# The join of two branches: from a stage of its own to the drain of the local transformer

### What is the reference?

```python
xn = _layernorm(x)
# branch A ends with:          return ctx @ out_w.T + out_b
# a layer of branch B:         x = attn_layer(shift_tokens(x), ...) + x
#                              x = ffn_layer(shift_tokens(x), ...) + x
x = x + attn_A(xn) + ffn_B(xn)
```

### What was edited?

`join` is gone. Its tiles are allocated in `local_transformer`, its three loads are issued in the prologue of that block, and its work is inserted at turn 49 and at the start of turn 50 of the drain. VectorE now makes two passes for each block of 512 tokens: the first adds projection, bias and input in one instruction, the second adds the stream of branch B. The output is stored from `x_again`. The exp table's warm-up is made only in turns that still have a tile.

```diff
-def local_transformer(nc, ctx, A, M):
+def local_transformer(nc, ctx, A, M, out):
...
+        def joining(u):
+            return isinstance(u, int) and u == GROUPS_B + 1
...
 # SyncE, prologue
                     weights_mlp(0)
+                    for t, a in ((x0, "x_t"), (w_a, "a_wo"), (b_a, "a_bo")):
+                        sp.dma_start(t[:], A[a]).then_inc(s_ld, 16)
...
 # SyncE, end
                 sp.wait_ge(s_wf, 64 * DEPTH)
+                for g in range(G):
+                    sp.wait_ge(s_ja, 2 * g + 2)
+                    sp.dma_start(out[:, BANK * g:BANK * (g + 1)], col(x0, g)).then_inc(s_out, 16)
+                sp.wait_ge(s_out, 16 * G)
...
 # TensorE
+                def join_turn():
+                    pe.wait_ge(s_qn, 2 * ALL + 2)
+                    for g in range(G):
+                        for t in range(4 * g, 4 * g + 4):
+                            mm = nc.tensor.transpose(ps[:, P * t:P * (t + 1)], M["ctx"][:, t, :], M["ident"][:])
+                        mm.then_inc(s_jt, 1)
+
+                def join_project(g):
+                    if g == 0:
+                        pe.wait_ge(s_ld, 48)
+                    pe.wait_ge(s_je, g + 1)
+                    nc.tensor.matmul(col(ps, g), w_a[:], col(ctx_a_t, g), start=True, stop=True).then_inc(s_jy, 1)
...
                             if three is not None:
                                 down(three)
+                            if joining(u):
+                                join_turn()
+                                join_project(0)
                         else:
...
                                 rstd_by_token(two)
+                            if joining(u):
+                                join_project(1)
+                                join_project(2)
...
                                 gate_up(two, c)
+                            if joining(u):
+                                join_project(3)
...
 # ScalarE
-                        if d == 0 and behind(u, 3) is not None:
+                        if d == 0 and behind(u, 3) is not None and exists(u, 0):
                             nc.scalar.activation(warm[:], M["eps"][:], ACT.Exp)
...
+                        if d % 2 == 0 and joining(u):
+                            for g in range(G):
+                                act.wait_ge(s_jt, g + 1)
+                                nc.scalar.activation(col(ctx_a_t, g), col(ps, g), ACT.Identity).then_inc(s_je, 1)
...
 # VectorE
+                def join_projected(g):
+                    dve.wait_ge(s_ld, 48)
+                    dve.wait_ge(s_jy, g + 1)
+                    V.scalar_tensor_tensor(out=col(x0, g), in0=col(ps, g), scalar=b_a[:], in1=col(x0, g),
+                                           op0=ALU.add, op1=ALU.add).then_inc(s_ja, 1)
+
+                def join_local(g):
+                    b, at = g * BANK // T, g * BANK % T
+                    dve.wait_ge(s_fo, GROUPS_L + GROUPS_B - GROUPS_L + (g + 1) * BANK // GROUP)
+                    dve.wait_ge(s_ja, 2 * g + 1)
+                    V.tensor_tensor(col(x0, g), col(x0, g), xa[:, b, 1 + at:1 + at + BANK], ALU.add).then_inc(s_ja, 1)
...
                             hidden(three, 2)
+                            if joining(u - 1):
+                                join_projected(3)
...
                             mlp_added(three)
+                            if isinstance(u, int) and joining(u - 1):
+                                join_local(3)
...
                             dve.sem_inc(M["passed"], 1)
+                            if joining(u):
+                                for g in range(2):
+                                    join_projected(g)
+                                    join_local(g)
...
                             hidden(two, 0)
+                            if joining(u):
+                                join_projected(2)
+                                join_local(2)
                             hidden(two, 1)
...
-def join(nc, A, M, out):
...
-            local_transformer(nc, own, A, M)
-        join(nc, A, M, out)
+            local_transformer(nc, own, A, M, out)
```

More of the change, by code:

```diff
@@ L952, in local_transformer @@
         hid = sb("hidden", [P, 3, GROUP])
+        x0, w_a, b_a = sb("x_again", [P, TOK]), sb("w_out_a", [P, P]), sb("b_out_a", [P, 1])
+        ctx_a_t = sb("ctx_a_t", [P, TOK])
+        col = lambda t, g: t[:, BANK * g:BANK * (g + 1)]
+        s_ld = sem("join_loads")
+        s_jt = sem("join_turned")
+        s_je = sem("join_turned_out")
+        s_jy = sem("join_projected")
+        s_ja = sem("join_added")
+        s_out = sem("join_stores")
         s_fix = M["b_constants"]
```

### What does the profiler show before the change?

The page is one execution under the profiler, slowest core; times in us unless marked ns, Lnnn a source line. Parts: engine busy times, 40 slices in busy tenths (PEclk is TensorE's granted clock), DMA queues, the critical chain, the costliest instruction groups (busy, mean ns, idle before and its releaser), DMA issues. The chain is left out here.

```text
span 3596.0 us, 109691 instructions
## 1 busy us (share of the span) xinstructions
PE 2803.5 (78%) x41202; PEld 1925.8 (54%) x41203; DVE 2917.4 (81%) x5798; ACT 2977.3 (83%) x5825; POOL 805.5 (22%) x574
## 2 busy tenths in 40 slices
PE   5276666666666666667999999999999999999986
PEld 3144444444444444454666666666666666666664
DVE  5899999999999999977677777777777777777773
ACT  3999999999999999956787878777877778787874
POOL 0000000000000000004434343434344434434440
PEclk7555555555555555569999999999999999999998
DMA  0000000000000000102222222222222222222221
GB/s 23 6 8 8 8 8 7 6 7 7 7 8 8 8 8 8 38 17 57 55 55 72 62 55 69 59 60 56 73 55 58 70 59 65 50 74 53 65 49 36
DMA packets 93508, 134.37 MB, mean 37 GB/s; under 512 B 32512, under 2 KB 34688, under 8 KB 92928
## 3 DMA queue, kind: packets, MB, share of 16 engines
q1 hardware_dynamic: 93312, 131.89, 15.0%
HBM read 20.62 MB, written 1.05 MB: 6 GB/s over the span
## 5 line engine op out<-in xcount | busy, mean ns | idle before, releaser
L371 PE MATMUL ps<-q_stack,k_stack 72*128 72x128 bf16 x2048 | 417.7, 292 | 293.2 <-ACT exps_t_a L438 290.2
L423 ACT ACTIVATE junk_act<-scores,points 128x1024 bf16<-128x1024 f32 x512 | 582.2, 1147 | 34.7 <-DVE points L500 34.7
L371 PEld LDWEIGHTS ps<-q_stack,k_stack 72*128 72x128 bf16 x2048 | 278.2, 137 | 382.1 <-issue 367.7
L1505 ACT ACTIVATE exps_b<-ps,less_max,rnorm_q_scaled 128x64 f32<-128x64 f32 x1536 | 465.6, 443 | 19.2 <-DVE less_max L1667 17.9
L1184 POOL TENSOR_TENSOR k_cos<-k_normed,rotary_scaled 128x1024 f32<-128x1024 f32 x96 | 226.4, 2358 | 897.8 <-PE ps L1267 679.2
L373 PE MATMUL ps<-minus_ident,drops 128*128 128x128 bf16 x2048 | 423.9, 295 | 0.0
L358 PE MATMUL ps<-k_stack,q_stack 72*128 72x512 bf16 x512 | 232.4, 573 | 225.8 <-DVE scores L470 206.2
L1248 PE MATMUL ps<-w_qkv,x_tile 128*128 128x512 f32 x768 | 385.0, 605 | 14.2 <-DVE k_normed L1654 7.1
L657 POOL COPY v_head<-v_a 128x64 f32<-128x64 f32 x32 | 7.6, 238 | 1506.5 <-PE ps L386 1479.6
L470 DVE TENSOR_SCALAR_CACHE_REDUCE scores<-ps 128x1024 f32<-128x1024 f32 x256 | 309.8, 1218 | 37.6 <-PE ps L358 36.5
L438 ACT ACTIVATE exps_t_a<-ps 128x512 f32<-128x512 f32 x512 | 280.0, 593 | 38.9 <-PE ps L373 38.9
(11 more groups left out here) (208 smaller groups left out, 6498.2 us busy)
## 6 DMA issues: line engine op xcount, KB each, us to landing
v_windows<-v_tok SPq DMA_DIRECT2D x1536, 64.0 KB
w_qkv<-b_wqkv SPq DMA_DIRECT2D x18, 512.0 KB, 3.6
q_stack<-w_qkv SPq DMA_DIRECT2D x288, 16.0 KB
k_stack<-b_tables SPq DMA_DIRECT2D x288, 16.0 KB
w_o<-b_wo SPq DMA_DIRECT2D x6, 512.0 KB, 3.6
w<-b_w SPq DMA_DIRECT2D x6, 341.0 KB, 3.1
w<-b_w SPq DMA_DIRECT2D x6, 192.0 KB, 2.9
x<-x_t SPq DMA_DIRECT2D x1, 1024.0 KB, 4.9
```

Of the source, the lines that this page charges most:

```text
L371: nc.tensor.matmul(out, ks[:, n % SLOTS, P * c:P * (c + 1)], qs[:, n % SLOTS, P * j:P * (j + 1)], start=True, stop=False)
L423: nc.scalar.activation(junk_a[:, j % 2, :], S[:, g, j, :], ACT.Sign, bias=at, accum_out=cnt[:, g, k, j:j + 1]).then_inc(s_ct, 1)
L1505: ins = nc.scalar.activation(pe_[:, h, :], ps[:, at:at + 2 * WIN], ACT.Exp, bias=less[:, h:h + 1], scale=rq[:, d % 2, h:h + 1])
```

### How fast was the old version?

| what | before |
|---|---|
| median of 3 runs | 3596.79 us (3595.0 to 3599.38) |
| profiled execution, its own time | 3597.72 us |
| its span | 3596.0 us |
| TensorE, busy | 2803.5 us (78%) |
| VectorE, busy | 2917.4 us (81%) |
| ScalarE, busy | 2977.3 us (83%) |
| GpSimd, busy | 805.5 us (22%) |

### Faster or slower?

About level: a run takes 0.44% less time than it did.

| what | before | after |
|---|---|---|
| median of 10 runs | 3597.94 us (3588.66 to 3607.99) | 3583.06 us (3575.68 to 3591.95) |
| ratio of the times | | 0.9956, 95% interval 0.9943 to 0.997 |
| profiled execution, its own time | 3597.72 us | 3575.68 us |
| its span | 3596.0 us | 3573.9 us |

The changed kernel is faster by 0.44%, about 16 us, with an interval of about 11 to 21 us (0.3% to 0.57% of 3597.94); the two medians differ by 14.9 us. The two profiled executions differ by more, 22.1 us, because single executions of either kernel spread over some 16 to 19 us.

What follows compares the result with a forecast made beforehand. The prediction took one serial chain behind the last feed-forward sum, 18.71 us, to bound the end. 15.5 us gained less 1.7 us of drain delay made 13.8 us, so 3596.8 becomes 3583 us, range 3578 to 3588.

Steps and rivals of the forecast that it cites:

- the chain behind the last sum: From the last feed-forward sum to the end, 18.71 us of serial work; about 3.2 us remain, so 15.5 us go.
- the dropped table loads lay in ScalarE's idle time: Exp table loads dropped on ScalarE: they already lay in its idle time; no gain was counted for them.
- the moved work would cost the drain 1.7 us: Drain on TensorE: inserted turns and projections delay rstd matmul 0.1 to 0.3, gate matmuls 1.3, last down projection 0.2 us.
- VectorE's inserted additions: Drain: the work inserted on VectorE, like ScalarE's, falls mostly into their waits; no cost was given for it.
- The sum behind it: Whole kernel: 15.5 us gained behind the last sum less 1.7 us lost in the drain, 13.8 us, from 3596.8 to 3583.
- a drain at the higher clock and 3580 us: Drain's TensorE clock: staying at the higher level gives 3580 us; projections all at the lower give about 3585.
- the loop ahead of the drain might slow at other addresses: Loop before the drain: half a microsecond more in some 45 turns costs 22 us, giving 3605; slower at 0.04.

### Why the time fell, and where the prediction was right and wrong

The main cause: the join's independent work no longer stands behind the last feed-forward sum. Before, 18.71 us of the span lay behind the end of that sum: 3.37 us of TensorE's waiting for loads issued only there, the projections, twelve additions in a row on VectorE, and the store. After, it is 3.16 us, one addition of 0.69 and the last store. That is 15.55 of the 16.3 us by which the traces differ from the last tile's context turns to the end; the measured ratio of 0.9956 (0.9943 to 0.997) is 11 to 21 us.

Runs with parts of the change split the 15.55 us. With the loads alone issued early, the stretch behind the last sum was 14.35 us (4.36 of the gain, most of it the wait of 3.37; 0.79 came because the projections ran at the higher clock, 3.60 us instead of 5.40, and VectorE could begin sooner behind them); with the whole join inside the transformer's block but behind its drain, loads early and two additions for each block instead of three, 11.40 us (2.95 more); the place in the drain is the rest, 8.24 us.

- That the chain behind the last sum sets the end, and that all but one addition and a store leaves it, with 15.5 us to be gained: right, 15.55 measured. It put three quarters of the additions among what leaves; eleven of the twelve left, four by being merged with another and seven by moving ahead.
- That the dropped table loads lay in ScalarE's idle time: right. With them put back in the changed kernel, the way from the last tile's context turns to the end took 35.08 us against 34.92. A load took 1.28 us, and ScalarE still waited 1.60 and 2.80 us for TensorE behind two of them. The Trainium skill (ScalarE: Activation LUTs, What ACT_TABLE_LOAD costs) has about 1283 ns for the load itself, and the trace agrees.
- That the moved work would cost the drain 1.7 us: this step failed, in its size and its sign. It had TensorE's turns and projections make the rstd matmul 0.1 to 0.3 us late, the gate matmuls 1.3 and the last down projection 0.2. From TensorE's last variance matmul to the rstd matmul it is 5.31 us before and after. From there the gate matmuls begin after 2.25 us instead of 2.58, and from their start the down projection after 4.93 instead of 5.97. The two projections ahead of the gate matmuls did hold these up, by 0.2 us and not 1.3: they began 0.33 us behind the end of their input on GpSimd, and 0.14 before the change. From the last tile's context turns to the last sum it was 31.76 us instead of 32.50.
- What failed in it: the gaps and the matmuls were priced at the clock that the kernel before had been granted there, as if the inserted work left it alone. With TensorE's inserted work alone added to the kernel before, its results unread, the granted clock from the last rstd matmul to the last sum was 1.00 instead of 0.69, and that stretch took 8.85 us instead of 10.71. The three kernels with such work show 1.00 there and the three without it 0.69 or 0.70, in one trace each. In the changed kernel the twelve gate matmuls took 1.89 + 1.06 us instead of 4.80, a projection about 1.0 instead of 1.35. The Trainium skill (TensorE: Matmul & The Clock Gate, Part 1: The HAM clock gate) ties the clock, half or full, to how busy the engine has been of late; the trace agrees: 1.00 with the turns and projections in the gaps, 0.69 without them.
- VectorE's inserted additions, said to fall mostly into waits, cost about 0.5 us: from the last rstd matmul to the last sum it was 9.34 us with them and 8.85 us with TensorE's work alone, and the last third of the gate matmuls waited 0.80 us for VectorE's `hidden` instead of 0.31.
- The time of 3583 us met the median of 3583.06, and that it met it so closely is luck. It set out from 3596.8 us, the median of three executions, where ten gave 3597.94. The sum behind it was 13.8 us, the medians differ by 14.9, and the traces show 16.3: 15.55 behind the last sum and 0.74 in the drain, where the sum had charged 1.7. The case that the prediction named beside its own, a drain at the higher clock and 3580 us, is nearer to what the trace shows from the last variance matmul on. The interval of the ratio, 11 to 21 us, holds both sums, so it is the traces, not the times, that settle the step.
- That the loop ahead of the drain might slow at other addresses: not seen. From the first load of branch B to the last tile's context turns it took 1935.62 us after and 1939.44 before; two more kernels with the changed loop took 1937.92 and 1938.86, two more with the old one 1938.28 and 1941.42. There is no slowdown of 22 us; whether the loop became a little faster, these single executions leave open.

The 5.8 us by which the start of the drain came earlier in the profiled execution after are not ascribed to the change. Of them 2.0 lie in branch A, which it leaves alone; with the exp table's warm-up alone put back, the same loop reached that point 2.5 us later; and the execution profiled after is 7.4 us below the median of its ten, the one profiled before within 0.3 us of its own.

### What carries over to other kernels?

Work that closes a kernel should be split by what it needs: all that doesn't need the last result goes ahead of it, into the waits of the drain, its loads further still, so that behind the last result stand one operation and one store. When work is inserted into a drain in which TensorE mostly waits, price both the inserted and the old matmuls at either level of the clock, since the insertion itself can decide which one is granted. Where executions spread by more than the effect, cut the traces at common events and compare the stretches.

### What did the runs show of the hardware?

- Added TensorE work made a stretch shorter: 10.71 to 8.85 us with six instructions more in it and eighteen more in the stretch ahead, at a granted clock of 1.00 instead of 0.69 (2.4 GHz, and a mix of the two levels).
- The same instructions met the fall of the clock at different times: from the start of the last tile's context turns to the next rstd matmul it took 8.61 or 8.62 us at 0.97 to 1.00 in five executions, and 11.79 us at 0.71 in one.
- A pause ahead of four projections did not settle their clock by itself: behind a wait of 3.37 us they took 5.40 us at a granted clock of 0.69, and behind a wait of 3.34 us, in the kernel with TensorE's work added in the drain, 3.70 us at 1.00. Where they followed the turns without a wait they took 3.60 us.
